# A two-layer graph attention kernel: order of the preparations, of SyncE's issues, and of the first groups' row steps

### Which function is being tuned?

```python
for l in range(2):                      # N=6250 nodes, E=106250 edges sorted by dst, D=128
    hh = h @ W[l]
    rh = r_h @ Wr[l]                    # r_h: edge rows (106250 x 128)
    hs = hh[src]
    e = hs @ a[:d] + (hh @ a[d:2*d])[dst] + rh @ a[2*d:]
    e = where(e > 0, e, 0.01 * e)
    alpha = segment_softmax(e, dst)
    agg = segment_sum(alpha[:, None] * (hs + rh), dst)
    h = relu(agg + hh @ Loop[l])
x = layernorm(x + h)
```

### What does the change do?

The weight products and their copies come ahead of the penalties and of the dense groups' preparations, the latter's products go to other PSUM banks, and three penalties are made from differences of dst x BIG in place of comparisons and multiplications. SyncE stores the result of a group one step later, behind the index and edge-row loads of the next group, and in the last layer the residual rows move by one step as well. In layer 0 the rows of the first eight groups are laid behind the sums (before: the first four, in both layers), and the dense window is scored ahead of the next group's.

```diff
--- before.py
+++ after.py
@@ -53,7 +53,7 @@
 
 
 PLAIN = 2 * RING
-LATE_ROWS = RING
+LATE_ROWS = 2 * RING
 
 
 def split(groups):
@@ -582,11 +582,11 @@
         DVE_ONES, DVE_DST = 11, 13
         DVE_TURNED = 20
         DVE_MASKS = 36
-        DVE_ROWS = 55
-        DVE_TILES = 63
-        DVE_ATT = 78
-        DVE_TURNS = 80
-        DVE_ALL = 86
+        DVE_TURNS = 39
+        DVE_ROWS = 56
+        DVE_TILES = 64
+        DVE_FAULTS = 79
+        DVE_ALL = 84
 
 
         SELECTORS = [(identity, 0, -1, 1.0), (shift_down, 1, -1, 1.0), (shift_up, -1, -1, 1.0),
@@ -749,10 +749,14 @@
                     sp.sem_inc(passed, 1)
                     sp.dma_start(window[:, slot % 2, :],
                                  node_table(l)[bass.ds(at, P), :]).then_inc(window_loaded[slot], 16)
-                    if not (isinstance(i, int) and i < RING):
-                        store(l, i - RING, slot, n - RING)
-                    if l == L - 1:
-                        sp.dma_start(residual[:, slot, :], x[bass.ds(at, P), :]).then_inc(residual_loaded[slot], 16)
+                    if not (isinstance(i, int) and i <= RING):
+                        store(l, i - RING - 1, (slot - 1) % RING, n - RING - 1)
+                    if l == L - 1 and not (isinstance(i, int) and i == 0):
+                        load_own_rows(i - 1, (slot - 1) % RING)
+
+                def load_own_rows(i, slot):
+                    at = base_of(GD + i)
+                    sp.dma_start(residual[:, slot, :], x[bass.ds(at, P), :]).then_inc(residual_loaded[slot], 16)
 
                 def store_features(quarter):
                     b0, b1 = QUARTERS[quarter]
@@ -821,6 +825,9 @@
 
                 def finish_layer(l, more):
 
+                    store(l, GS - RING - 1, RING - 1, (l + 1) * GS - RING)
+                    if l == L - 1:
+                        load_own_rows(GS - 1, RING - 1)
                     for slot in range(RING):
                         more(slot)
                         if slot == RING - 1:
@@ -983,14 +990,23 @@
             step(V.memset(step_pen[:], 0.0))
             assert made[0] == DVE_MASKS
 
-            step(V.tensor_tensor(step_pen[:, :, 1:K], dst_f[:, :, 1:K], dst_f[:, :, 0:K - 1], ALU.not_equal))
-            step(V.tensor_scalar(step_pen[:], step_pen[:], -BIG, None, ALU.mult))
+            dve.wait_ge(weights_loaded, NW)
+            for l in range(L):
+                for c in range(3):
+                    ins = V.tensor_scalar(att_wide[:, l, c, :], ones[:], att_sb[:, 3 * l + c:3 * l + c + 1],
+                                          None, ALU.mult)
+            step(ins)
+            dve.wait_ge(pe_made, 2)
+            step(V.tensor_copy(w_turned[:], spare[2][:, 0:L * D].rearrange("p (l d) -> p l d", l=L)))
+            step(V.tensor_copy(wr_turned[:], spare[2][:, L * D:2 * L * D].rearrange("p (l d) -> p l d", l=L)))
+            assert made[0] == DVE_TURNS
+            step(V.tensor_scalar(unsorted[:], dst_f[:], BIG, None, ALU.mult))
+            step(V.tensor_tensor(step_pen[:, :, 1:K], unsorted[:, :, 0:K - 1], unsorted[:, :, 1:K], ALU.subtract))
             step(V.tensor_copy(back_pen[:], step_pen[:, :, K:0:-1]))
-            step(V.tensor_tensor(head_pen[:], dst_f[:], dst_f[:, :, 0:1].broadcast_to([P, G, K]), ALU.not_equal))
-            step(V.tensor_scalar(head_pen[:], head_pen[:], -BIG, None, ALU.mult))
-            step(V.tensor_tensor(tail_pen[:], dst_f[:], dst_f[:, :, K - 1:K].broadcast_to([P, G, K]),
-                                 ALU.not_equal))
-            step(V.tensor_scalar(tail_pen[:], tail_pen[:], -BIG, None, ALU.mult))
+            step(V.tensor_tensor(head_pen[:], unsorted[:, :, 0:1].broadcast_to([P, G, K]), unsorted[:],
+                                 ALU.subtract))
+            step(V.tensor_tensor(tail_pen[:], unsorted[:], unsorted[:, :, K - 1:K].broadcast_to([P, G, K]),
+                                 ALU.subtract))
             step(V.tensor_scalar(carry_pen[:, 1:G], base_step[:, 1:G], partition[:, 0:1], -BIG,
                                  ALU.not_equal, ALU.mult))
 
@@ -1017,37 +1033,7 @@
             step(V.tensor_copy(dst_c[:], dst_tiles_int[:]))
             step(V.tensor_copy(places_f[:], places_int[:]))
             assert made[0] == DVE_TILES, made[0]
-            dve.wait_ge(pe_made, 2)
-            step(V.tensor_tensor(step_c[:], dst_c[:], spare[1][:, 0:GD * K].rearrange("p (g k) -> p g k", k=K),
-                                 ALU.subtract))
-            step(V.tensor_scalar(wide_c[:], step_c[:], float(SPAN - 1), None, ALU.is_gt))
-            step(V.tensor_reduce(faults[:, 4:5], wide_c[:], AX.XY, ALU.max))
-            step(V.scalar_tensor_tensor(key_c[:], key_c[:], float(SPAN), step_c[:], ALU.mult, ALU.add))
-            for h in range(2):
-                step(V.tensor_scalar(place_at[:, h, :], places_f[:, h, :], spare[1][0:HALF, 2 * P + h:2 * P + h + 1],
-                                     None, ALU.add))
-            step(V.tensor_tensor(place_at[:], place_at[:],
-                                 base[0:HALF, 0:GD].unsqueeze(1).broadcast_to([HALF, 2, GD]), ALU.subtract))
-            step(V.tensor_tensor(shared[:], spare[1][:, 3 * P:3 * P + 1], base[:, GD:GD + 1], ALU.is_equal))
-            step(V.tensor_tensor(shared[:], shared[:], from_first[:, 0:1], ALU.mult))
-            step(V.tensor_tensor(shift_at[:], partition[:], base[:, GD:GD + 1], ALU.add))
-            step(V.tensor_tensor(shift_at[:], shift_at[:], base[:, GD - 1:GD], ALU.subtract))
-            step(V.tensor_scalar(to_last[:], column[0:1, :], float(P - 1), None, ALU.is_equal))
-            step(V.tensor_tensor(reach[:], base[:, GD + 1:GD + 2], base[:, GD - 1:GD], ALU.subtract))
-            step(V.tensor_scalar(faults[:, 5:6], reach[:], float(P), None, ALU.is_lt))
-
-            dve.wait_ge(weights_loaded, NW)
-            for l in range(L):
-                for c in range(3):
-                    ins = V.tensor_scalar(att_wide[:, l, c, :], ones[:], att_sb[:, 3 * l + c:3 * l + c + 1],
-                                          None, ALU.mult)
-            step(ins)
-            assert made[0] == DVE_ATT
             dve.wait_ge(pe_made, 3)
-            step(V.tensor_copy(w_turned[:], spare[2][:, 0:L * D].rearrange("p (l d) -> p l d", l=L)))
-            step(V.tensor_copy(wr_turned[:], spare[2][:, L * D:2 * L * D].rearrange("p (l d) -> p l d", l=L)))
-            assert made[0] == DVE_TURNS
-            dve.wait_ge(pe_made, 4)
             for l in range(L):
                 V.tensor_copy(w_loop[:, l, :], ps_sum[l][:, 0:D])
                 V.tensor_scalar(dst_wide[:, l, :], ones[:], ps_chain[:, l:l + 1], None, ALU.mult)
@@ -1055,11 +1041,32 @@
                 V.tensor_copy(any_vec[:, l, :], spare[l][:, D:2 * D])
                 ins = V.tensor_copy(edge_vec[:, l, :], spare[l][:, 2 * D:3 * D])
             step(ins)
-            step(V.tensor_reduce(fault_row[:], ps_chain[0:1, P:P + 6], AX.X, ALU.max))
-            step(V.tensor_scalar(fault_row[:], fault_row[:], 1.0, None, ALU.min))
+            dve.wait_ge(pe_made, 4)
+            step(V.tensor_tensor(step_c[:], dst_c[:], ps_turns[:, 0:GD * K].rearrange("p (g k) -> p g k", k=K),
+                                 ALU.subtract))
+            step(V.tensor_scalar(wide_c[:], step_c[:], float(SPAN - 1), None, ALU.is_gt))
+            step(V.tensor_reduce(faults[:, 4:5], wide_c[:], AX.XY, ALU.max))
+            step(V.scalar_tensor_tensor(key_c[:], key_c[:], float(SPAN), step_c[:], ALU.mult, ALU.add))
+            for h in range(2):
+                step(V.tensor_scalar(place_at[:, h, :], places_f[:, h, :], ps_turns[0:HALF, 2 * P + h:2 * P + h + 1],
+                                     None, ALU.add))
+            step(V.tensor_tensor(place_at[:], place_at[:],
+                                 base[0:HALF, 0:GD].unsqueeze(1).broadcast_to([HALF, 2, GD]), ALU.subtract))
+            step(V.tensor_tensor(shared[:], ps_turns[:, 3 * P:3 * P + 1], base[:, GD:GD + 1], ALU.is_equal))
+            step(V.tensor_tensor(shared[:], shared[:], from_first[:, 0:1], ALU.mult))
+            step(V.tensor_tensor(shift_at[:], partition[:], base[:, GD:GD + 1], ALU.add))
+            step(V.tensor_tensor(shift_at[:], shift_at[:], base[:, GD - 1:GD], ALU.subtract))
+            step(V.tensor_scalar(to_last[:], column[0:1, :], float(P - 1), None, ALU.is_equal))
+            step(V.tensor_tensor(reach[:], base[:, GD + 1:GD + 2], base[:, GD - 1:GD], ALU.subtract))
+            step(V.tensor_scalar(faults[:, 5:6], reach[:], float(P), None, ALU.is_lt))
+
+            assert made[0] == DVE_FAULTS, made[0]
             step(V.tensor_scalar(below[:], column[:], partition[:, 0:1], None, ALU.is_lt))
             step(V.memset(empty_sums[:], 0.0))
             step(V.memset(empty_sums[:, S_COLS:S_COLS + 1], -BIG))
+            dve.wait_ge(pe_made, 5)
+            step(V.tensor_reduce(fault_row[:], ps_vec[0:1, 0:6], AX.X, ALU.max))
```

(30 more changed lines are left out.)

### What did one profiled run look like?

How to read it: one execution, slowest core, us unless ns; L and a number is a source line. 1 busy time by engine, 2 the same in 40 slices (tenths; PEclk the granted TensorE clock), 3 DMA queues, 4 the chain that set the end, 5 groups by cost and what they waited for, 6 DMA issues and landing times. The chain is left out here.

```text
span 2071.1 us, 37426 instructions
## 1 busy us (share of the span) xinstructions
PE 1730.7 (84%) x8563; PEld 1339.4 (65%) x8563; DVE 1481.4 (72%) x7931; ACT 858.7 (41%) x2861; POOL 1515.2 (73%) x1582
## 2 busy tenths in 40 slices
PE   1778889989888988899848788999888889988997
PEld 1556667757676766677636566777667666766675
DVE  6887668866776776676535676787778777877865
ACT  0232445344434543454323334453444354435633
POOL 7567677777777777777647777777777777777773
PEclk8687889988988998899968877999899989989998
DMA  7385455545544554544455544554555355544541
GB/s 198 91 150 130 113 137 126 128 113 129 126 109 114 132 127 107 126 117 111 102 142 130 130 113 116 133 134 109 128 133 140 97 132 138 133 115 127 125 115 38
DMA packets 352095, 254.24 MB, mean 123 GB/s; under 512 B 51839, under 2 KB 325753, under 8 KB 351865
## 3 DMA queue, kind: packets, MB, share of 16 engines
q1 hardware_dynamic: 301945, 148.64, 27.3%
q0 software_dynamic: 49920, 103.08, 22.2%
HBM read 239.78 MB, written 11.80 MB: 121 GB/s over the span
## 5 line engine op out<-in xcount | busy, mean ns | idle before, releaser
L1674 PE MATMUL ps_sum<-planes 128*128 128x260 f32 x3120 | 928.3, 438 | 23.0 <-ACT planes L2007 18.3
L617 POOL DMA_INDIRECT planes<-hidden,src_idx x780 | 750.8, 963 | 265.5 <-issue 236.5
L617 POOL DMA_INDIRECT planes<-features,src_idx x676 | 657.1, 972 | 212.3 <-issue 211.1
L1674 PEld LDWEIGHTS ps_sum<-planes 128*128 128x128 f32 x3120 | 627.2, 216 | 153.4 <-issue 37.0
L1111 DVE CUSTOM_DVE_ANT_0 product<-planes,ps_vec 128x256 f32<-128x256 f32 x1560 | 550.7, 417 | 14.7 <-PE ps_vec L1623 7.2
L2007 ACT ACTIVATE planes<-planes,alpha 128x128 f32<-128x128 f32 x1560 | 505.0, 393 | 3.9
L1071 DVE TENSOR_SCALAR planes<-column,rel 128x128 f32<-128x128 f32 x1560 | 322.3, 297 | 3.1 <-issue 1.7
L2014 ACT ACTIVATE alpha<-lowered 128x13 f32<-128x13 f32 x120 | 25.6, 213 | 483.5 <-DVE lowered L1161 483.4
L1650 PE MATMUL ps_chain<-shift_down,run_fwd 128*1 128x128 f32 x240 | 51.2, 299 | 204.4 <-DVE run_bwd L1136 204.4
L1650 PEld LDWEIGHTS ps_chain<-shift_down,run_fwd 128*1 128x1 f32 x240 | 10.3, 81 | 219.4 <-DVE run_bwd L1136 217.9
L617 POOL DMA_INDIRECT planes<-x,src_idx x104 | 102.7, 988 | 49.9 <-issue 49.6
(11 more groups left out here) (307 smaller groups left out, 2379.8 us busy)
## 6 DMA issues: line engine op xcount, KB each, us to landing
planes<-edge_attr SPq DMA_DIRECT2D x120, 832.0 KB
planes<-hidden,src_idx POOLq DMA_INDIRECT x780
planes<-features,src_idx POOLq DMA_INDIRECT x676
src_row<-row_table SPq DMA_DIRECT2D x8, 832.0 KB
hot_edges<-edge_attr SPq DMA_DIRECT2D x8, 832.0 KB, 8.4
hidden<-result SPq DMA_DIRECT2D x60, 64.5 KB
window<-x SPq DMA_DIRECT2D x60, 64.0 KB
window<-hidden SPq DMA_DIRECT2D x60, 64.0 KB
```

Of the source, the lines that this page charges most:

```text
L617: nc.gpsimd.indirect_dma_start(planes[:, X_OF[slot], t, 0:width], None, what[0:N, :], bass.IndirectOffsetOnAxis(ap=src_idx[:, slot, t:t + ...
L1674: ins = T.matmul(ps_sum[b][:, 0:S_COLS], planes[:, HOT_OF[slot], t, 0:D], added_of(slot, t), start=t == 0, stop=alone and t == K - 1)
```

### What were the times without the change?

| | |
|---|---|
| median of 3 runs | 2072.81 us (2068.76 to 2080.15) |
| profiled execution | 2072.93 us, span 2071.1 us, granted clock 0.87 |
| busy: PE / DVE / ACT / POOL | 84% / 72% / 41% / 73% |
| POOL gathers L617 (features, 676) | 657.1 us busy, 972 ns each, 212.3 us idle before them, by issue |
| POOL gathers L617 (hidden, 780) | 750.8 us busy, 963 ns each, 265.5 us idle before them, most by issue |
| PE edge sums L1674 (3120) | 928.3 us busy, 438 ns each |
| DVE scores L1111 (1560) | 550.7 us busy, 417 ns each |
| DVE one-hots L1071 (1560) | 322.3 us busy, 297 ns each |

### Did it help?

Run time went down by 0.7%.

The changed kernel took 2058.51 us (median of 7 runs, 2054.45 to 2060.77), the kernel before 2071.77 us (median of 7, 2068.76 to 2080.15): ratio 0.993, 95% interval 0.9912 to 0.9947. The medians lie 13.3 us apart; the two profiled executions, 2054.45 and 2072.93 us, lie 18.5 us apart, as the one of the changed kernel was its fastest.

A forecast was written before the change was run, and what follows sets the result against it. The prediction held that what counts is how early GpSimd's gathers get past the first groups, with 25.6 us of stops the most to win there. 4 + 4 + 4 = 12 us off 2072.8 gave 2061 us, range 2047 to 2072.

The forecast's parts named there:

- three terms of 4 us: Gains forecast before 247 us: 4 us for preparations, 4 us for SyncE's later store, 4 us for rows laid late.
- Removed stops reappear: GpSimd's early stops, 25.6 us in all: most of a removed stop only reappears in front of a later sum.
- The preparations at 4 us: Start of layer 0: VectorE loses near 6 us of waits and penalty work; 4 us counted at the first sum.
- The store's 4 us: SyncE's store order: group 6 loads 10 us earlier; 4 us gained from the store's wait in the last stop before 247 us.
- The rows at 1 us a group: TensorE waits 25.3 us for next runs, 60 to 200 us; four changed groups gain 1 us each, 4 us.
- the way named to a slower kernel: Late rows make VectorE wait some 5 us more in each of four groups: 8 us more, 2081 us; slower: 0.05.

### Why the time fell, and what the prediction had right and wrong

**The main cause.** In layer 0 two chains run against each other until about 230 us: GpSimd's gathers into a ring of four slots, and the vector and matrix engines that sum the groups up and free the slots. Behind that point GpSimd gathers without a stop to the end of the layer, mostly one gather in 1.25 us (0.94 us busy, 0.30 us to the next). So the time depends on when it gets to the gathers of group 14, which follow its last early stop, and that moved from 246.70 to 229.53 us: 17.2 us of the 18.5 us between the two profiled executions. The eight kernels profiled (before, changed, each part undone and each done alone) bear this out: from that gather, which starts between 229.53 and 246.70 us, to the end of the span it takes 1823.1 to 1826.9 us in six of them, and 1819.5 and 1832.7 us in the other two. Over the whole span the granted clock was no higher in the changed kernel (0.867 to 0.877 over its runs, 0.867 to 0.883 before). It took an earlier start and quicker sums of groups 5 to 7, with the index loads no longer held up behind a store. The rows laid late lowered the time by themselves (ratio 0.9975, interval 0.9962 to 0.9988), and so did the preparations (0.9973, 0.9961 to 0.9986). The store's place did nothing measurable by itself (0.9997, 0.9985 to 1.0009). With it put back in the changed kernel the time was 3.6 us longer by medians; the intervals overlap (0.9931 to 0.9966 and 0.9912 to 0.9947), and in the trace the first gather of group 14 comes 4.1 us later. The Trainium skill, "DMA: Bandwidth & Descriptors", section "SWDGE vs HWDGE vs iDMA", says that the descriptors of DMAs issued from GpSimd, indirect ones among them, are computed there by software. The trace agrees that a gather occupies the engine: each keeps it busy for 0.94 us or more.

**The level: right.** The prediction said 12 us less, 2061 us; measured were 13.3 us less, 2058.5 us. It read from the trace that GpSimd stopped for 25.6 us in all and never again in the layer, that this was the most to be won there, and that what lies before is carried to the end. The stops fell to 11.4 us in the trace. That the sum came so near is in part luck: of its three terms of 4 us, that of the store rests on a wait that the change left as it was; that of the late rows stands for sums that came 17.4 us closer, of which more than half was lost again; and that of the preparations was too small for the first sum.

**Removed stops reappear: right.** The prediction held that taking away the stop of 16.68 us before 107 us only moves it in front of a later sum, as the vector side was the slower one. With the store's place changed alone this stop went, others came in its place (3.10 us before 109 us, up to 8.68 us between 150 and 250 us), and the time did not change. With it put back alone in the changed kernel the stop was 13.96 us, and the time rose by 3.6 us only.

**The preparations at 4 us: the size at the first sum was 6.4 us.** The prediction added up VectorE's waits of 1.96 and 4.35 us and 0.7 us of penalty work to near 6 us, where they make 7.0 us, and took 2 us off for a window load that waits for the row table's store and a full queue. Both waits went, and the flag `general`, with which the loop starts, was known 7.3 us earlier. SyncE's first issue came 5.8 us earlier, so 1.5 us were lost, and the first sum came 6.4 us earlier. On the total the runs give 5.1 us (done alone) and 2.4 us (undone alone), to either side of 4 us. In the trace with them done alone the last stop grew to 8.33 us and the gathers got past it only 2.0 us earlier, so where its 5.1 us come from is not shown; that execution was the slowest of its runs.

**The store's 4 us: wrong as a term of its own, and for a wrong reason.** Done alone it gave nothing; only beside the other two parts does it come to about 4 us (3.6 us by medians). The prediction put it down to the last stop before 247 us, part of which it ascribed to the wait for a result's store. That stop did not shrink, it grew from 6.64 to 9.86 us. In the timeline of SyncE's queue it is another wait that holds the indices of group 14, here in the changed kernel:

```profile
202.24 0.58 SPq L742 DMA_DIRECT2D mask_row<-row_masks  x1
223.39 0.35 SPq L800 DMA_DIRECT2D alpha_table<-alpha_d  x1
224.77 0.34 SPq L750 DMA_DIRECT2D window<-x  x1
226.04 0.35 SPq L739 DMA_DIRECT2D hidden<-result  x1
226.85 0.34 SPq L686 DMA_DIRECT2D src_idx<-src  x1
```

and in the kernel before:

```profile
221.90 0.89 SPq L742 DMA_DIRECT2D mask_row<-row_masks  x1
240.32 0.35 SPq L796 DMA_DIRECT2D alpha_table<-alpha_d  x1
...
243.32 0.36 SPq L739 DMA_DIRECT2D hidden<-result  x1
243.81 0.36 SPq L686 DMA_DIRECT2D src_idx<-src  x1
```

In the changed kernel SyncE issues nothing for 20.6 us, until the dense group's weights exist (ScalarE makes them at 223.09 us, at 240.01 us before) and can be stored (`alpha_table`). Group 10 was summed at 221.7 us, and the indices that this frees are issued at 226.85 us, 5.2 us later; in the kernel before the same two are 238.6 and 243.81 us, 5.2 us as well. The change left this wait where it was. What the store's place does is keep the stop near 100 us away: with the store put back that stop is 13.96 us, so long that from 119 us on GpSimd's own pace, and no longer the sums, sets when the gathers get to group 14.

**The rows at 1 us a group: the right wait, much too small at the sums.** The prediction took a part of TensorE's 25.3 us of waits for the next group's runs, as it held that the chain through VectorE stays. The waits fell by 9.1 us (to 16.2 us) from 60 to 200 us, and where the rows were changed they all but went. From 124 to 190 us, before and after (waits of PE: us, times, longest):

```profile
PE ps_chain L1650 <- DVE run_bwd L1136: 14.3, 4, 5.2
```

```profile
PE ps_chain L1660 <- DVE run_bwd L1143: 2.1, 2, 1.8
```

So 12.2 us of these waits went there, and the sums of groups 5 to 7 came 17.4 us closer. The rest is read from the traces, and not tested apart: with the rows amid the sums, VectorE also waits for TensorE. In the kernel before, around the fifth sum, it waits for the columns (`peak_b`) and for the sum, so the averages start late:

```profile
144.78 0.24 DVE L1155 SCALAR_TENSOR_TENSOR peak_b<-head_pen,ps_chain,peak_a 128x13 f32<-128x13 bf16 x1 [1.70 <-PE ps_chain L1657]
...
148.90 0.16 DVE L1172 TENSOR_SCALAR total<-ps_sum 128x1 f32<-128x1 f32 x1 [3.18 <-PE ps_sum L1683]
```

From 124 to 190 us its waits for the columns fell from 6.9 to 3.2 us, and those for the sum, 4.4 us before, went. With the waits gone VectorE is nearly full: it is busy for 17.95 and 17.48 us of the stretches from 140 to 160 and from 160 to 180 us, 13.71 and 15.11 us before.

Of the 17.4 us, 7 us were given back over groups 8 to 10. VectorE isn't full there (15.54 and 13.12 us of the stretches from 180 to 200 and from 200 to 220 us); the slow gap between two sums that the fifth had before (25.0 us), the first with the next group's rows amid it, is now at the ninth (20.3 us) and tenth (20.5 us). Of the rest the total got 4.8 us (done alone, where the stop of 16.81 us for the indices of group 6 stayed and limited the gain) to 6.6 us (undone alone). That these waits would grow and eat the gain, the way named to a slower kernel, did not happen.

**What stays open.** The three parts alone add up to 11.3 us by medians and all together gave 13.3 us; the intervals are too wide to say that they help one another. Whether rows or preparations are worth more isn't settled either, nor what took back 7 us over groups 8 to 10. In the rows' part the late rows, the dense window's place and the first four groups of layer 1, whose rows are no longer late, were not tried apart; from layer 1's first gather to the end of the span it is 1018.0 us in the changed kernel and 1015.7 us before. How much of the quicker sums is owed to TensorE's higher clock in them (below) isn't separated. Moving the store of the dense weights out of the way of the index loads wasn't tried.

### What carries over to other kernels?

Where a producer with a ring of slots and its consumer take turns at being slow, look for the producer's last stop: what comes before it is carried to the end, up to the sum of the stops, and a stop removed earlier than that is worth only what the consumer can follow. An in-order issuing stream hides its waits: here the last stop is booked on an index load, and the cause is the instruction ahead of it in the stream, read from the gap in that queue's timeline. The waits of one engine do not bound what a reordering in front of them is worth, as the other engine's answers move as well (12.2 us of waits and 17.4 us of sums here).

### What did the runs show of the hardware?

TensorE's granted clock was higher with the late rows: from 120 to 180 us its mean was 0.77 before (a mix of its two levels, 1.2 and 2.4 GHz) and 0.83 in the changed kernel, with 44.63 and 52.26 us of PE busy. It was 0.83 and 0.83 in the two kernels with late rows and one other part undone, 0.84 with the late rows alone, 0.76 with the rows undone, and 0.80 and 0.73 with the store's place alone and with the preparations alone. The two kernels' rows by stretch, before and after (us, PE, PEld, DVE, ACT, POOL busy, clock, DMA share, GB/s):

```profile
120.00:180.00 60.00, 44.63 (x192) 34.01 (x190) 46.66 (x299) 19.54 (x69) 44.35 (x46) 0.77 0.79 162
```

```profile
120.00:180.00 60.00, 52.26 (x243) 40.62 (x244) 51.68 (x320) 23.38 (x81) 45.39 (x48) 0.83 0.60 145
```

What a level costs shows in the pair of matmuls that adds the carried sums and ends a group. The pair that ends group 5 took 1.07 us at 147.79 us in the kernel before, where the granted clock was 0.50 from 147 to 149 us, and the one that ends group 6 took 0.60 us at 147.10 us in the changed kernel, at 1.00.
